# Moving the feed-forward's residual buffers into the output weights' first quarters, on eight NeuronCores

## The chip, the cores and the metric

The program runs on the 8 cores of one Trainium2 chip. Each core computes two of the sixteen sequences and exchanges nothing with the others. The metric is the device time of the slowest core in microseconds. The kernel before was timed three times: median 2872.76 us, from 2852.21 to 2951.41 us.

## The reference

The input is x of shape (16, 2048, 2048) in float32. One layer is computed, in two residual steps:

- x = x + attention(layernorm(x)): 16 heads of 128, causal, with a linear position bias per head, then the output projection with Wo.
- x = x + ffn(layernorm(x)): a dense 2048 x 2048 product with W plus a bias b, and to it a low-rank part. For each token, eight gate logits are formed, the two largest are kept and put through a softmax, and the gated sum of two of eight rank-16 updates (lora_A, lora_B) is added.

So for each token: out = x2 + layernorm(x2) W^T + b + sum over the two chosen experts of gate * (layernorm(x2) A^T) B^T, where x2 is the value after attention.

## The kernel before

A core handles one sequence (s = 0, then s = 1) after the other. The 2048 tokens are 16 rows of 128; the 2048 columns of a result are 4 quarters of 512. The parts of a sequence that the change touches are these.

**Output projection, "b units".** 64 units in order b = 0 to 63, row i = b // 4, quarter og = b % 4. A unit is 16 matmuls of 128 x 512 into one of two PSUM banks (`b_matmul`, L873). The eight first units are mixed into the last attention head. VectorE adds the residual chunk xc that SyncE (SP) loaded (`b_evict`, L675), and takes the layer norm's statistics (L637, L643). After the fourth quarter of a row, ScalarE asks for the row to be saved to memory as x2 (L618), and writes the normalised row in bf16 to `xm0` or `xm1` (`norm`, L567); SP then has it transposed by DMA into `zT` (`second_transpose`, L339).

**Feed-forward, "c units".** 64 units, 16 matmuls each (L891) and a 17th that adds the low-rank part (L897). The order is groups of four rows: quarter 0 of rows 0 to 3, then quarter 1, and so on (`c_unit`). SP reads the chunk of x2 back into one of eight buffers (`cx0` to `cx7`, for the last 16 units `dx0` to `dx7`), GpSimd (POOL) adds the bias `fbx` to it (`add_bias`, L436), VectorE adds the PSUM bank (`c_evict`, L686), ScalarE has it stored (L627). A unit can start when the unit two before it has been evicted, so at the start of the feed-forward the third unit (c = 2) waits for the first eviction.

**Low-rank rows.** Beside the units, `XA_AT` and `WT_AT` place the low-rank work by a unit's number u (b units are 0 to 63, c units 64 to 127): the product with lora_A and the gate's weights for row i (16 matmuls of 136 columns, L912), and the turned, gated product (L918). After each fourth row `gates` runs some twenty small VectorE operations (L700 to L766) with one exponential on ScalarE between them (L594), ahead of that unit's eviction.

**Where things lie.** `wo`, the output projection's weights, fills a 64 KB region as four quarters, one for each og. Unit 60 is the last that reads quarter 0, unit 61 the last of quarter 1, unit 62 of quarter 2, unit 63 of quarter 3. Before the change the bias `fbx` lies in quarter 2 and the eight chunk buffers in quarter 3. Quarters 2 and 3 of the feed-forward's weights `wf` lie over `x2r0`, `x2r1`, `xm0`, `xm1` and the xc buffers, and can be loaded only when the last row's x2 is saved and its transposition has landed; the first half of `wf` comes earlier (L465).

**Order.** Each engine works through its own list in order, and so does each engine's issue of DMAs. SP's list at the change is: the four fb pieces (L383), chunks 0 to 3 (L393), transposition of row 14, transposition of row 15, chunks 4 and on. POOL's list is: bias adds 0 to 3, quarter 2 of `wf`, adds 4 and 5, quarter 3, adds 6 and on. ScalarE's list is: per row save and norm, then the stores of c units.

Of the kernel before, what the change touches and what calls it, by code (L numbers as in the profile page):

```python
# [121 lines left out]
def unit_b(s, b):  # L122

    return NU * s + NGR + b
# [41 lines left out]

XA_AT = {max(13, 4 * _i + 11): _i for _i in range(NT)}
WT_AT = {(82 + _i % 4 if _i >= 12 else 16 * (_i // 4) + 26 + _i % 4): _i for _i in range(NT)}  # L170

# [19 lines left out]
class Sems:  # L193
# [1 line left out]
             "rcp", "zn", "zx0", "zx1", "zx2", "ones", "bn", "st", "lnv", "rs", "neg", "nmr", "ap",  # L195
             "tp_mm", "tp_cp",
             "xq0", "xq1", "xt0", "xt1", "xs0", "xs1", "xr0", "xr1", "xr2", "xr3",
             "mt0", "mt1", "xa_mm", "gate", "gexp", "wx", "wt_mm", "wt_cp", "cst", "cstb", "lag", "fbx", "fbz", "fba",
             "xl0", "xl1", "xl2", "xl3", "xc0", "xc1", "xc2", "xc3", "x2s0", "x2s1",
             "wob", "wfb", "wv", "wq", "wk", "bt",  # L200
             "wol0", "wol1", "wol2", "wol3", "wfl0", "wfl1", "wfl2", "wfl3",
# [20 lines left out]
def build_program():  # L222
# [15 lines left out]
    with es:  # L238
# [3 lines left out]
        def sbuf(name, cols, dt):  # L242
# [3 lines left out]

        B.update(overlay(
            nc, es, "X_", 65536, [("xnT", 4 * NDC * 512, BF16)], [("wo", 4 * NDC * 512, BF16)],
            [("X2", 2 * NDC * 512, BF16), ("fbx", D, F32), ("X3", NDC * 256, BF16)]
            + [(f"cx{i}", 512, F32) for i in range(8)]))  # L250


        B.update(overlay(
# [55 lines left out]
def sync_program(e, B, D_, S):  # L309
# [32 lines left out]
    for s in range(NSEQ):  # L342
# [31 lines left out]
        for b in range(12, NB):  # L374
            load_residual(s, b)
            if b == 12 or b % 4 == 1:
                second_transpose(s, (b - 9) // 4)
        for c in range(NB):
            i, og = c_unit(c)
            if c == 0:  # L380
                e.wait_ge(S["pp_mm"], unit_b(s, NB))
                for q in range(4):
                    e.dma_start(B["fbx"][:, q * 512:(q + 1) * 512],  # L383
                                D_["fb"].ap()[:, q * 512:(q + 1) * 512]).then_inc(S["fbx"], 16)
            if c == 32:
                e.wait_ge(S["pp_mm"], unit_c(s, 16))
                e.dma_start(B["fbz"][:, :], D_["fb"].ap()).then_inc(S["fbz"], 16)
            if c == 48:
                e.wait_ge(S["pp_mm"], unit_c(s, 32))
            if c >= 8:  # L390
                e.wait_ge(S[f"os{c % 8}"], 16 * (8 * s + c // 8))
            e.wait_ge(S[f"x2s{i % 2}"], 16 * (8 * s + i // 2 + 1))
            e.dma_start(c_chunk(B, c), D_["x2"].ap()[s][i][:, og * 512:(og + 1) * 512]  # L393
                        ).then_inc(S[f"cc{c % 8}"], 16)
            if c == 3:
                second_transpose(s, 14)
                second_transpose(s, 15)
    for b in range(8):
        e.wait_ge(S[f"os{b}"], 16 * 16)

# [26 lines left out]
def add_bias(e, s, c, B, S):  # L427

    i, og = c_unit(c)
    fb = B["fbx" if c < 48 else "fbz"]  # L430
    e.wait_ge(S[f"cc{c % 8}"], 16 * (8 * s + c // 8 + 1))
    if c == 0:
        e.wait_ge(S["fbx"], 64 * (s + 1))
    if c == 48:
        e.wait_ge(S["fbz"], 16 * (s + 1))
    e.tensor_tensor(c_chunk(B, c), c_chunk(B, c), fb[:, og * 512:(og + 1) * 512],  # L436
                    ALU.add).then_inc(S["fba"], 1)
# [9 lines left out]
def pool_program(e, B, D_, S):  # L447
# [8 lines left out]
    for s in range(NSEQ):  # L456
# [10 lines left out]
                        ).then_inc(S[f"wfl{k // 4}"], 16)  # L467
        for c in range(NB):
            add_bias(e, s, c, B, S)
            if c == 3:  # L470
                e.wait_ge(S["ap"], ln_second(s, NT - 1) + 1)
                for b in range(2):
                    e.wait_ge(S[f"x2s{b}"], 16 * (8 * s + 8))
                load_quarter(e, B["wf"], D_["wfb"], 2, S["wfl2"])
            if c == 5:
                for b in range(2):
                    e.wait_ge(S[f"mt{b}"], 16 * (8 * s + 8))
                e.wait_ge(S["pp_ev"], unit_b(s, NB))
                load_quarter(e, B["wf"], D_["wfb"], 3, S["wfl3"])
            if s == 0 and c in (20, 30):  # L480
                for b in range(2):
                    e.wait_ge(S[f"xs{b}"], 16 * 8)
                q = (c - 20) // 10
                load_quarter(e, B["xnT"], D_["xr"], q, S[f"xr{q}"])
            if s == 0 and c == 55:
                for b in range(8):
                    e.wait_ge(S[f"os{b}"], 16 * 6)
                e.wait_ge(S["fba"], 48)
                load_quarter(e, B["xnT"], D_["xr"], 2, S["xr2"])
                load_quarter(e, B["xnT"], D_["xr"], 3, S["xr3"])  # L490
            if s == 0 and c == 59:
                e.wait_ge(S["pp_mm"], unit_c(0, 52))
                load_first_weights(e, B, D_, S)
# [103 lines left out]
def scalar_program(e, B, D_, S):  # L597
# [5 lines left out]
    for s in range(NSEQ):  # L603
# [8 lines left out]
            if s == 0:  # L612
                next_norm(e, sp, B, S)
        for i in range(NT):
            if i in (5, 9, 13):
                gate_exp(e, s, i // 4 - 1, B, S)
            e.wait_ge(S["pp_ev"], unit_b(s, 4 * i + 3) + 1)
            e.dma_start(D_["x2"].ap()[s][i], B[f"x2r{i % 2}"][:, :]).then_inc(S[f"x2s{i % 2}"], 16)  # L618
            if i >= 2:
                e.wait_ge(S[f"mt{i % 2}"], 16 * (8 * s + i // 2))  # L620
            norm(e, ln_second(s, i), B[f"x2r{i % 2}"], B[f"xm{i % 2}"], B, S)
        for c in range(NB):
            if c == 7:
                gate_exp(e, s, 3, B, S)
            i, og = c_unit(c)
            e.wait_ge(S["pp_ev"], unit_c(s, c) + 1)
# [477 lines left out]
```

## Time and profile before

| what | value |
|---|---|
| median of 3 runs | 2872.76 us |
| profiled execution | 2864.74 us |
| its span, slowest core (core 4) | 2863.2 us |
| the other cores' spans | 2837.0 to 2859.5 us |
| mean granted TensorE clock | 0.986 to 0.990 |
| PE busy on core 4 | 2729.3 us (95%) |
| DVE, ACT, POOL busy | 1535.5, 1030.0, 418.1 us |

PE is TensorE's matmul, PEld its weight load, DVE VectorE, ACT ScalarE, POOL GpSimd, SP SyncE. The profile is that of core 4, the slowest. An engine's idle time costs something only where the chain of waits that ended last runs through it; 85% of that chain is PE's own work.

### The profile page before, as it was taken

Reading aid. Unit: us, or ns where it says so; the run is one execution under the profiler, and the core shown is the slowest. Engines: PE = TensorE matmul, PEld = TensorE weight load, DVE = VectorE, ACT = ScalarE, POOL = GpSimd, SP = SyncE. Lnnn points to the kernel's source line nnn. Section 1 sums busy time; section 2 is a strip of 40 time slices with the busy share of each in tenths; the row PEclk is TensorE's granted clock in tenths of the full one; section 3 lists DMA queues with packets and bytes.
Section 4 is the critical chain, followed back from the end, with each engine's and each line's share of the span. In section 5 each row is a group of like instructions: output and inputs, shape, how many; then the busy total and the mean of one; then the engine's idle time right before and its main releaser. Section 6 shows DMA issues by size and latency. Waiting matters only on the chain.

```text
span 2863.2 us, 56926 instructions; the slowest of 8 cores (2837.0 to 2863.2 us)
## 1 busy us (share of the span) xinstructions
PE 2729.3 (95%) x17752; PEld 1588.9 (55%) x18020; DVE 1535.5 (54%) x3560; ACT 1030.0 (36%) x2129; POOL 418.1 (15%) x844
## 2 busy tenths in 40 slices
PE   5899999999999899989999999999999988998999
PEld 4556666666664444434456666666666544444444
DVE  6566677766666644421124556666666664443211
ACT  4366665544444412200003554444444452121000
POOL 0011110111112100043311111001110120002332
PEclk9999999999999999999999999999999999999999
DMA  8446666655656487687632222222221257877653
GB/s 228 94 100 123 128 129 134 108 82 72 98 77 133 112 206 204 162 230 217 174 106 51 44 43 39 40 40 40 42 38 25 40 153 132 212 202 199 173 155 123
DMA packets 266528, 336.82 MB, mean 118 GB/s; under 512 B 180480, under 2 KB 180608, under 8 KB 255744
## 3 DMA queue, kind: packets, MB, share of 16 engines
q1 hardware_dynamic: 214976, 155.35, 24.9%
q0 software_dynamic: 28224, 110.70, 20.6%
q10 hardware_dynamic: 23040, 67.12, 6.3%
q8 instruction: 158, 2.59, 0.4%
q14 instruction: 130, 1.06, 0.2%
HBM read 284.41 MB, written 92.27 MB: 132 GB/s over the span
## 4 chain that ended last, share of the span: by engine, by line
PE 85%; DVE 5%; DMA 5%; issue 3%; SPq 1%; ACT 1%; POOL 1%; DVEq 0%; another core or an unknown queue 0%; ACTq 0%; POOLq 0%
PE pp L950 29%; PE pp L946 15%; PE pp L891 14%; PE pp L873 12%; PE pz L1004 7%; PE ps L1017 5%; PE pp L897 1%; PE pz L912 1%; DMA zTt<-xm1t 1%; DMA wvt<-wv 1%; DMA xb1t<-x 1%; DVE bs1t L637 1%; SPq L339 1%; DMA zTt<-xm0t 1%; DMA cx5t<-x2d 0%
## 5 line engine op out<-in xcount | busy, mean ns | idle before, releaser
L946 PE MATMUL pp<-wvt,xnTt 128*128 128x256 bf16 x4096 | 513.0, 275 | 13.9 <-DMA wvt<-wv 10.1
L950 PE MATMUL pp<-xnTt,wqt 128*128 128x512 bf16 x2048 | 516.4, 379 | 8.0 <-DMA wqt<-wq 5.7
L950 PE MATMUL pp<-xnTt,wkt 128*128 128x512 bf16 x2048 | 516.4, 379 | 3.1
L891 PE MATMUL pp<-wft,zTt 128*128 128x512 bf16 x2010 | 467.1, 384 | 21.3 <-DVE cx0t L686 14.1
L873 PE MATMUL pp<-wot,zTt 128*128 128x512 bf16 x1996 | 456.9, 381 | 10.7 <-DVE x2r1t L675 4.5
L946 PEld LDWEIGHTS pp<-wvt,xnTt 128*128 128x128 bf16 x4096 | 400.1, 99 | 78.8 <-issue 11.8
L891 PEld LDWEIGHTS pp<-wft,zTt 128*128 128x128 bf16 x2048 | 201.6, 99 | 265.2 <-issue 31.1
L873 PEld LDWEIGHTS pp<-wot,zTt 128*128 128x128 bf16 x2048 | 198.7, 98 | 236.2 <-issue 15.5
L950 PEld LDWEIGHTS pp<-xnTt,wqt 128*128 128x128 bf16 x2048 | 198.8, 98 | 186.8 <-issue 6.3
L950 PEld LDWEIGHTS pp<-xnTt,wkt 128*128 128x128 bf16 x2048 | 198.6, 98 | 183.7
L833 DVE TENSOR_SCALAR sp1t<-ps 128x512 f32<-128x512 f32 (+3 forms) x384 | 220.9, 575 | 108.3 <-PE ps L1017 81.8
L833 DVE TENSOR_SCALAR sp0t<-ps 128x512 f32<-128x512 f32 (+3 forms) x384 | 221.0, 576 | 105.9 <-PE ps L1017 78.1
L833 DVE TENSOR_SCALAR sp2t<-ps 128x512 f32<-128x512 f32 (+3 forms) x384 | 221.1, 576 | 102.4 <-PE ps L1017 80.1
L609 ACT ACTIVATE pr0t<-sp0t,csttt 128x512 bf16<-128x512 f32 (+3 forms) x160 | 77.9, 524 | 348.7 <-DVE sp0t L833 342.2
L1017 PE MATMUL ps<-QT1t,KT1t 128*128 128x512 bf16 (+3 forms) x492 | 164.7, 335 | 1.3 <-DVE sp2t L833 1.1
L518 POOL TENSOR_SCALAR_AFFINE_SELECT pr0t<-pr0t 128x128 bf16<-128x128 bf16 x128 | 37.5, 293 | 869.2 <-ACT pr0t L609 869.2
L818 DVE RECIPROCAL zct<-pz 128x1 f32<-128x1 f32 x512 | 83.9, 164 | 146.6 <-PE pz L1004 140.6
L1017 PE MATMUL ps<-QT0t,KT0t 128*128 128x512 bf16 (+3 forms) x488 | 159.1, 326 | 0.2 <-DVE sp2t L833 0.2
L609 ACT ACTIVATE pr0t<-sp2t,csttt 128x512 bf16<-128x512 f32 (+3 forms) x140 | 71.6, 541 | 87.4 <-DVE sp2t L833 79.2
L609 ACT ACTIVATE pr0t<-sp1t,csttt 128x512 bf16<-128x512 f32 (+3 forms) x142 | 73.7, 550 | 80.2 <-DVE sp1t L833 75.2
L609 ACT ACTIVATE pr1t<-sp1t,csttt 128x512 bf16<-128x512 f32 (+4 forms) x152 | 73.9, 521 | 66.6 <-DVE sp1t L833 62.5
L609 ACT ACTIVATE pr1t<-sp2t,csttt 128x64 bf16<-128x64 f32 (+4 forms) x152 | 72.4, 511 | 69.6 <-DVE sp2t L833 64.6
(199 smaller groups left out, 2966.1 us busy)
## 6 DMA issues: line engine op xcount, KB each, us to landing
wvt<-wv POOLq DMA_DIRECT2D x16, 1024.0 KB, 10.0
wqt<-wq POOLq DMA_DIRECT2D x32, 512.0 KB, 5.9
wkt<-wk POOLq DMA_DIRECT2D x32, 512.0 KB, 6.3
wot<-wobd POOLq DMA_DIRECT2D x32, 512.0 KB, 7.9
x2d<-x2r0t ACTq DMA_DIRECT2D x16, 1024.0 KB, 6.1
x2d<-x2r1t ACTq DMA_DIRECT2D x16, 1024.0 KB, 7.0
wft<-wfbd POOLq DMA_DIRECT2D x32, 512.0 KB, 8.7
xq0t<-x SPq DMA_DIRECT2D x8, 1024.0 KB, 7.4
```

The costliest lines, as they stand in the source:

```text
L339: e.dma_start(transposed_out(B["zT"], i), B[f"xm{i % 2}"][:, :], transpose=True).then_inc(S[f"mt{i % 2}"], 16)
L518: e.affine_select(B[f"pr{sp % 4}"][:, 0:128], B[f"pr{sp % 4}"][:, 0:128], [[1, 128]], ALU.is_ge, fill, base=0, channel_multiplier=-1).then ...
L609: x = e.activation(B[f"pr{sp % 4}"][:, col:col + w], B[f"sp{sp % 3}"][:, col:col + w], AF.Exp, bias=B["cst"][:, bcol:bcol + 1])
L637: x = e.bn_stats(B["bs"][n % 2][:, 6 * k:6 * k + 6], src)
L818: e.reciprocal(B["zc"][:, qt % 4:qt % 4 + 1], B["pz"][qt % 4][:, 128:129]).then_inc(S["rcp"], 1)
L833: e.tensor_scalar(B[f"sp{t % 3}"][:, 0:w], B["ps"][t % 2][:, 0:w], 1024.0, -1024.0, ALU.min, ALU.max).then_inc(S["clip"], 1)
L873: r = e.matmul(B["pp"][g % 2][:, :], B["zT"][:, z:z + 128], B["wo"][:, og * 8192 + dc * 512:og * 8192 + (dc + 1) * 512], start=(dc == 0), ...
L891: e.matmul(pp[:, :], B["zT"][:, z:z + 128], B["wf"][:, og * 8192 + dc * 512:og * 8192 + (dc + 1) * 512], start=(dc == 0), stop=False)
L946: r = e.matmul(pp[:, 0:256], B["xnT"][:, o:o + 128], B["wv"][:, dc * 256:(dc + 1) * 256], start=(dc == 0), stop=(dc == NDC - 1))
L950: r = e.matmul(pp[:, :], B["w" + kind][:, dc * DH:(dc + 1) * DH], tokens, start=(dc == 0), stop=(dc == NDC - 1))
L1004: r = e.matmul(B["pz"][q % 4][:, 0:129], B[f"pr{sp % 4}"][:, (q - q0) * 128:(q - q0 + 1) * 128], va[:, col:col + 129], start=(c == max(0, ...
L1017: e.matmul(B["ps"][t % 2][:, 0:w], B[f"KT{h % 2}"][:, c * 128:(c + 1) * 128], B[f"QT{h % 2}"][:, q0 * 128:q0 * 128 + w], start=True, stop= ...
```

## The change

The eight chunk buffers `cx` now lie in quarter 0 of the output weights' region and the bias `fbx` in the first half of quarter 1. SP waits for unit 60 instead of the end of the b units before chunk 0, and for unit 61 before the bias. Row 14's transposition stands before the chunks, row 15's before chunk 4. The bias comes in four pieces with a semaphore each, the first after chunk 1, the three others after chunk 5. The low-rank rows move to u = 4i + 15 (before: max(13, 4i + 11)), the turned products of rows 0 to 11 move by four units as well, and ScalarE's exponentials with them. Quarters 2 and 3 of `wf` are asked for by ScalarE, ahead of its first store, and no longer by POOL. For the next sequence, quarters 2 and 3 of the transposed x are read back at adds 20 and 30 and quarters 0 and 1 at add 55 (before: the other way round).

```diff
-XA_AT = {max(13, 4 * _i + 11): _i for _i in range(NT)}
-WT_AT = {(82 + _i % 4 if _i >= 12 else 16 * (_i // 4) + 26 + _i % 4): _i for _i in range(NT)}
+XA_AT = {4 * _i + 15: _i for _i in range(NT)}
+WT_AT = {(82 + _i % 4 if _i >= 12 else 16 * (_i // 4) + 30 + _i % 4): _i for _i in range(NT)}
...
-            [("X2", 2 * NDC * 512, BF16), ("fbx", D, F32), ("X3", NDC * 256, BF16)]
-            + [(f"cx{i}", 512, F32) for i in range(8)]))
+            [(f"cx{i}", 512, F32) for i in range(8)] + [("fbx", D, F32)]))
...
+        second_transpose(s, 14)
         for c in range(NB):
             i, og = c_unit(c)
             if c == 0:
-                e.wait_ge(S["pp_mm"], unit_b(s, NB))
-                for q in range(4):
-                    e.dma_start(B["fbx"][:, q * 512:(q + 1) * 512],
-                                D_["fb"].ap()[:, q * 512:(q + 1) * 512]).then_inc(S["fbx"], 16)
+                e.wait_ge(S["pp_mm"], unit_b(s, NB - 4) + 1)
+            for q in {2: (0,), 6: (1, 2, 3)}.get(c, ()):
+                e.wait_ge(S["pp_mm"], unit_b(s, NB - 3) + 1)
+                e.dma_start(B["fbx"][:, q * 512:(q + 1) * 512],
+                            D_["fb"].ap()[:, q * 512:(q + 1) * 512]).then_inc(S[f"fbx{q}"], 16)
+            if c == 4:
+                second_transpose(s, 15)
...
-            if c == 3:
-                second_transpose(s, 14)
-                second_transpose(s, 15)
...
-    if c == 0:
-        e.wait_ge(S["fbx"], 64 * (s + 1))
+    if c < 16 and c % 4 == 0:
+        e.wait_ge(S[f"fbx{og}"], 16 * (s + 1))
...
-            if c == 3:
-                e.wait_ge(S["ap"], ln_second(s, NT - 1) + 1)
-                for b in range(2):
-                    e.wait_ge(S[f"x2s{b}"], 16 * (8 * s + 8))
-                load_quarter(e, B["wf"], D_["wfb"], 2, S["wfl2"])
-            if c == 5:
-                for b in range(2):
-                    e.wait_ge(S[f"mt{b}"], 16 * (8 * s + 8))
-                e.wait_ge(S["pp_ev"], unit_b(s, NB))
-                load_quarter(e, B["wf"], D_["wfb"], 3, S["wfl3"])
...
-                q = (c - 20) // 10
+                q = c // 10
...
-                load_quarter(e, B["xnT"], D_["xr"], 2, S["xr2"])
-                load_quarter(e, B["xnT"], D_["xr"], 3, S["xr3"])
+                load_quarter(e, B["xnT"], D_["xr"], 0, S["xr0"])
+                load_quarter(e, B["xnT"], D_["xr"], 1, S["xr1"])
...
-            if i in (5, 9, 13):
+            if i in (6, 10, 14):
                 gate_exp(e, s, i // 4 - 1, B, S)
...
+        for b in range(2):
+            e.wait_ge(S[f"x2s{b}"], 16 * (8 * s + 8))
+        e.wait_ge(S["ap"], ln_second(s, NT - 1) + 1)
+        load_quarter(e, B["wf"], D_["wfb"], 2, S["wfl2"])
+        for b in range(2):
+            e.wait_ge(S[f"mt{b}"], 16 * (8 * s + 8))
+        load_quarter(e, B["wf"], D_["wfb"], 3, S["wfl3"])
         for c in range(NB):
-            if c == 7:
+            if c == 11:
                 gate_exp(e, s, 3, B, S)
```

## Rows read from the trace of the kernel before

**Rows 1.** Groups by line, PE: count | busy us, mean ns | idle before, releasers.

```profile
L891 PE MATMUL pp<-wft,zTt 128*128 128x512 bf16 x2010 | 467.1, 384 | 21.3 <-DVE cx0t L686 14.1 <-DVE cx7t L686 5.5
L912 PE MATMUL pz<-lagtt,zTt 128*128 128x136 bf16 x512 | 37.3, 229 | 17.5 <-DMA zTt<-xm1t 11.7 <-DMA zTt<-xm0t 5.7
```

**Rows 2.** Timeline, PE: start us, length us, matmuls [idle before, releaser]; feed-forward's start.

```profile
1211.45 3.62 PE L891 MATMUL pp<-wft,zTt 128*128 128x512 bf16 x16
1226.71 6.09 PE L891 MATMUL pp<-wft,zTt 128*128 128x512 bf16 x15 [7.76 <-DVE cx0t L686]
2623.76 5.60 PE L891 MATMUL pp<-wft,zTt 128*128 128x512 bf16 x15 [6.30 <-DVE cx0t L686]
2668.57 3.62 PE L891 MATMUL pp<-wft,zTt 128*128 128x512 bf16 x16
2672.23 3.62 PE L891 MATMUL pp<-wft,zTt 128*128 128x512 bf16 x16
```

**Rows 3.** Stretches: busy us (xcount) of each engine, then PE clock, DMA share, GB/s.

```profile
1204.00:1208.00 4.00, 4.00 (x31) 2.32 (x31) 1.93 (x3) 0.00 (x0) 0.00 (x0) 1.00 0.00 0
1228.00:1232.00 4.00, 4.00 (x11) 1.47 (x10) 0.00 (x0) 0.00 (x0) 3.03 (x5) 0.50 1.30 155
```

**Rows 4.** Timeline, POOL, feed-forward's start of sequence 0.

```profile
1224.02 1.26 POOL L436 TENSOR_TENSOR cx0t<-cx0t,fbxt 128x512 f32<-128x512 f32 x1 [75.80 <-DMA cx0t<-x2d]
1228.89 2.14 POOL L443 DMA_DIRECT2D wft<-wfbd  x4
```

**Rows 5.** Timeline, SP's issues (length is issue time), same stretch.

```profile
1190.20 3.34 SPq L339 DMA_TRANSPOSE zTt<-xm1t  x1
1211.69 1.97 SPq L383 DMA_DIRECT2D fbxt<-fb  x4
1213.75 0.96 SPq L393 DMA_DIRECT2D cx0t<-x2d  x1
1217.10 8.74 SPq L339 DMA_TRANSPOSE zTt<-xm0t  x1
```

**Rows 6.** Timeline, output projection's units 13 to 16: PE, SP, DVE.

```profile
1016.91 1.97 PE L912 MATMUL pz<-lagtt,zTt 128*128 128x136 bf16 x16 [5.72 <-DMA zTt<-xm0t]
1026.50 1.11 PE L912 MATMUL pz<-lagtt,zTt 128*128 128x136 bf16 x16
2423.37 1.97 PE L912 MATMUL pz<-lagtt,zTt 128*128 128x136 bf16 x16 [11.71 <-DMA zTt<-xm1t]
1018.56 0.53 SPq L331 DMA_DIRECT2D xc2t<-x  x1
2414.58 1.12 SPq L331 DMA_DIRECT2D xc2t<-x  x1
2423.88 0.69 DVE L675 TENSOR_TENSOR x2r1t<-pp,xc2t 128x512 f32<-128x512 f32 x1 [14.01 <-DMA xc2t<-x]
```

**Rows 7.** Spans of the cores, the second slowest.

```profile
core 3: 2859.5 us, clock 0.987
```

**Rows 8.** Timeline, row 14's last eviction (DVE) and normalisation (ACT), sequence 0.

```profile
1196.91 0.69 DVE L675 TENSOR_TENSOR x2r0t<-pp,xc3t 128x512 f32<-128x512 f32 x1 [2.74 <-PE pp L873]
1200.24 2.10 ACT L567 ACTIVATE xm0t<-x2r0t,mv0t 128x2048 bf16<-128x2048 f32 x1
```

**Rows 9.** Timeline around two gate chains, units 23 and 71, sequence 1: DVE, PE.

```profile
2457.71 0.19 DVE L734 TENSOR_TENSOR gttt<-csttt,gttt 128x32 f32<-128x32 f32 x1
2648.12 1.23 DVE L734 TENSOR_TENSOR gttt<-csttt,gttt 128x32 f32<-128x32 f32 x1
2463.20 3.61 PE L873 MATMUL pp<-wot,zTt 128*128 128x512 bf16 x16 [0.64 <-DVE x2r1t L675]
2656.26 4.91 PE L891 MATMUL pp<-wft,zTt 128*128 128x512 bf16 x16 [2.99 <-DVE cx7t L686]
```

**Rows 10.** DMA issues, units 0 to 33, sequence 0: KB each, median us to landing.

```profile
xc1t<-x SPq DMA_DIRECT2D x10, 256.0 KB, 3.6
```

**Rows 11.** DMA issues, feed-forward's start, sequence 1.

```profile
wft<-wfbd POOLq DMA_DIRECT2D x8, 512.0 KB, 11.6
```

More of the change, by code:

```diff
@@ L197 @@
              "xq0", "xq1", "xt0", "xt1", "xs0", "xs1", "xr0", "xr1", "xr2", "xr3",
-             "mt0", "mt1", "xa_mm", "gate", "gexp", "wx", "wt_mm", "wt_cp", "cst", "cstb", "lag", "fbx", "fbz", "fba",
+             "mt0", "mt1", "xa_mm", "gate", "gexp", "wx", "wt_mm", "wt_cp", "cst", "cstb", "lag", "fbx0", "fbx1", "fbx2", "fbx3", "fbz", "fba",
              "xl0", "xl1", "xl2", "xl3", "xc0", "xc1", "xc2", "xc3", "x2s0", "x2s1",
```

## The prediction

> **What bounds the kernel now.** TensorE is busy for nearly the whole span, so I looked for the places where it stands idle and sorted them by what ended the wait. The groups by line give three that the change touches [rows 1]: the feed-forward's matmuls waited 14.1 us in total for the eviction of chunk 0 and 5.5 us for that of chunk 7, and the low-rank matmuls 17.5 us for transpositions. There are two sequences, so each is a sum of two places or so.
>
> The first place is the start of the feed-forward. Its first unit begins at 1211.45; two units run, and the third starts only after 7.76 us of idling in sequence 0 and 6.30 us in sequence 1 [rows 2]. A unit's 16 matmuls then take 6.09 and 5.60 us instead of 3.62, and the granted clock of 1228 to 1232 reads 0.50, the 1.2 GHz level, after that idling [rows 3]. Why does it wait? GpSimd's bias add for chunk 0 starts at 1224.02, released by the chunk's DMA [rows 4]. SP asked for that chunk at 1213.75, behind 1 MB of bias that it could ask for only at 1211.69, once the last output unit had freed the buffers [rows 5]. The DMA engines moved nothing from 1204 to 1208 and were full afterwards (share 1.30 at 1228 to 1232) [rows 3]. So the wait is one of late asking: bytes that could have moved in an empty stretch are queued in a full one.
>
> The second place is units 13 to 16 of the output projection. The low-rank rows 0 and 1 stand at units 13 and 15 and wait 5.72 us (sequence 0) and 11.71 us (sequence 1) for their transpositions [rows 6]. The slowest core sets the time, so I work on core 4; core 3 ends 3.7 us before it [rows 7].
>
> **The change, part by part.** The sum is made against the profiled execution, 2864.74 us: a span of 2863.2 and 1.5 around it. The median of the three runs stands 8.0 above that, the lowest 12.5 below.
>
> *Chunks and bias into quarters 0 and 1.* If chunk 0 is ready in time, the two waits go: 7.76 + 6.30 = 14.06. So does the slow unit after each: 6.09 - 3.62 = 2.47 and 5.60 - 3.62 = 1.98, together 4.45. That is -18.5 at most [rows 2].
>
> Is it ready? In the new order SP's transposition of row 14 comes first. Row 14's last eviction is at 1196.91 and its normalised row ready at 1200.24 + 2.10 = 1202.34 [rows 8]. The third gate chain now stands in unit 59, ahead of this eviction; at unit 23 such a chain made the unit after next wait 0.64 us [rows 9]. That unit would start about one unit (3.5) after the evicted one ends, and of this an eviction needs 0.69 [rows 8] and some 0.2 of waiting, so the eviction was 3.5 - 0.9 + 0.64 = 3.2 late. Row 14 is thus ready at about 1205.5. Its transposition costs 3.34 of SP's issue on a free queue [rows 5], so chunk 0 is asked for at about 1209, and chunk 1 and the first 256 KB of bias by 1210. A 256 KB load lands 3.6 us after its issue when the queue is calm [rows 10], and 1224.02 - 1213.75 = 10.3 when it was full [rows 4, 5]. Here half a megabyte of transposition stands ahead, but no bias: I take 6. So bias and chunk are there at 1216, the add of 1.26 ends at 1217.3, the eviction at 1218.2. TensorE wants it after two units of 2672.23 - 2668.57 = 3.66 [rows 2], counted from 1211.45 less the 1.0 of a low-rank row that leaves the output units: 1217.8. So a wait of about half a microsecond is left; with a landing time of 3.6 none, with 10.3 some 4.7 plus a slow unit, 7 in all per sequence.
>
> The second transposition is next in SP's list. It waits for row 15's norm, ready 1202.34 - 1196.91 = 5.4 after that row's last eviction [rows 8]; with 3.34 of issue and one of the landing times above, chunk 4 and its bias come 13 to 20 us into the feed-forward; TensorE wants chunk 4 evicted at 6 x 3.66 + 1 = 23. I put a total of 2 us per sequence for what is still late at chunks 0, 4 and 8: +4, bounds 0 and +14.
>
> *Low-rank rows four units later.* In sequence 1 the wait for row 1 goes, but the same queue holds another: residual chunk xc2 of unit 14 was asked for only at 2414.58, behind the transposition, and its eviction came at 2423.88 after 14.01 us [rows 6]. TensorE needs that for unit 16 in either kernel. Before, row 1 and unit 15 still ran after 2423.37, so unit 16 started near 2429; now it can start at 2424.7, with one row (1.0) still owed, and I count 0.5 for a slow unit: -2.8. In sequence 0 row 1 ran at 1026.50 and unit 16 after 1030.9; xc2, asked for at 1018.56, lets it start at about 1024.4; owed 1.0 and 0.5: -5.0. Together -7.8; bounds 0 (if a core without such a wait sets the end) and the whole 17.5 + 2 x (1.97 - 1.11) = 19.2.
>
> *Gate chains.* They keep their length. The last one moves from c = 7 to c = 11, where it again stands before an eviction. It cost 5.5 us of waiting in total [rows 1] and a slow unit after each (4.91 instead of 3.62 in sequence 1 [rows 9]). One of its operations took 1.23 there and 0.19 in the output units, where GpSimd has no adds [rows 9]. I take 0, bounds -8 (no add beside it) and +3. The Trainium skill's page "SBUF — State Buffer", section "Who interferes with whom", says that a VectorE instruction with two SBUF inputs and a GpSimd instruction that reads SBUF block each other; the two durations agree, and by it the new place costs as much as it meets adds.
>
> *Last weights asked for by ScalarE.* GpSimd loses two stretches of 2.14 us of issue, which nobody waited for, and asks no more at 1228.89 [rows 4]; ScalarE asks as soon as row 15 is saved. The price on ScalarE is that chunk 0's store waits behind it (a rival below). I take 0.
>
> *Rest.* Reading back quarters 0 and 1 last for the next sequence: at add 55 of 64 at least nine units, 33 us, are still to run, and a 512 KB piece lands in 11.6 us in the busiest stretch [rows 11]; 0. The four separate bias semaphores and the three later pieces: 0.
>
> Sum: -18.5 + 4 - 7.8 = -22.3; 2864.7 - 22.3 = **2842 us**.
>
> **The rivals.**
>
> *The wait moves to chunk 0's new place in the queue.* The chunk loads stand behind a transposition whose issue took 8.74 us of SP when the queue was full [rows 5]. If loads land after 10.3 us, 7 per sequence instead of 2 are left: +10 on the forecast, 2853. For it: the half-microsecond balance above. Against: the DMA engines are empty just then [rows 3].
>
> *More goes.* If xc2 too comes on time, the low-rank term is -19.2 and nothing is late at the chunks: 2864.7 - 18.5 - 19.2 = 2827. Against: the 14.01 us belong to xc2 itself [rows 6], and the change leaves its place.
>
> *Slower, by the stores.* ScalarE works in order: it now waits for both last transpositions, asks for 4 MB of weights, and only then stores chunk 0. SP may load chunk 8 only after that store. Row 15 is ready at 1217, its transposition issued by 1226 if that takes 8.74 again [rows 5]; quarter 3 follows, and its pieces at 11.6 [rows 11], or twice that behind quarter 2's, keep the queue until 1238 to 1250. A store and a load of 6 each and an add of 1.3 bring chunk 8 to 1251 to 1263. It is wanted at 1210.5 + 10 x 3.66 + 2 = 1249. At the late end that is 14 us and a slow unit of 2.5 per sequence, +33: 2875, slower than before. It decides when weights hold the store beyond about 1236. For it: full DMA engines after the start [rows 3]. Against: the transposition's 8.74 were spent in a full queue, and the bias and chunk loads that filled it now come earlier. The page "DMA: Bandwidth & Descriptors" of the Trainium skill, section "Queues, rings and completion order", says that an engine consumes one ring's descriptors in order and takes turns between rings. By it the store can't pass the weights, SP's loads can; no row here shows which.
>
> *Nothing to see.* Another wait on the slowest core takes the place, 2860 to 2866; the spread between cores (core 3 [rows 7]) comes from such waits.
>
> **How the numbers follow.** Forecast 0.52 (2832 to 2852 with its bounds), moved wait 0.22 (2853), more 0.12 (2827), stores 0.08 (2875), nothing 0.06. The range of 2822 to 2865 leaves out the stores and part of the last two. Two per cent, about what a measurement of this kernel can tell from no change, is 57 us; all the waits that the change touches, with their slow units, make less than that. So within 2% gets 0.96; 0.02 are left on either side for what no case here holds.
>
> **What would show it.** In the new profile the feed-forward's matmuls should have at most 1 to 3 us of idling before c = 2, with no slow unit after; chunk 0's add should start near the first unit's end; the low-rank matmuls should show no wait for a transposition, and the output matmuls a wait of 1 to 10 us for xc2's eviction in its place. Chunk 8's add should end before c = 9 does. I am wrong if chunk 0's add is released 5 us or more after the first unit's end, if TensorE waits at c = 10 for chunk 8, or if the wait at c = 11 grows.

## The result, and the profile after

The changed kernel took 2849.57 us in the median of 20 runs, the kernel before, run beside it, 2878.57 in 20; the ratio is 0.9942 with a 95% interval of 0.9914 to 0.9969. The two medians take in runs in which the cores of one die or of both had a lower granted clock and took longer; the ratio leaves such runs out on both sides, so it is not the medians' quotient. On the 2864.7 us of the profiled execution that is 16.6 us less (9 to 25). The forecast said 22.3 less.

The ratio follows the slowest of eight cores, and which core that is changes from run to run. For the terms I therefore also use two means over the eight cores: the span, over the runs that the ratio uses, against the same of the kernel before, and TensorE's idle time in the output projection and feed-forward of one profiled execution, added up from its timeline by what ended each wait. The spans' mean is 2846.7 before (21 runs in the first comparison) and 2836.5 after (16 runs, another comparison): -10.2. The waits' mean is 27.4 before and 22.4 after. The spans fall by more than the waits; for one thing, the slow unit behind a long wait counts in the span alone (4.45 us at c = 2 on core 4 before). The kernel before has itself a mean span between 2843.7 and 2848.2 in the four comparisons made, so a difference of spans across comparisons is uncertain by some 4 us.

The profile after is that of core 6, span 2868.6; cores 6 and 7 have a mean granted clock of 0.979 and 0.980 in this execution, the others 0.987 to 0.992; their spans are some 26 us above the mean of the others. So I read core 4, the core of the rows before. Its groups by line, which answer to [rows 1]:

```profile
L890 PE MATMUL pp<-wft,zTt 128*128 128x512 bf16 x2012 | 464.3, 382 | 18.0 <-DVE cx3t L685 8.1 <-DVE cx0t L685 3.7 <-DVE cx4t L685 2.5
L872 PE MATMUL pp<-wot,zTt 128*128 128x512 bf16 x1998 | 457.3, 382 | 32.0 <-DVE x2r1t L674 21.7 <-DVE x2r0t L674 4.2 <-issue 1.8
...
L911 PE MATMUL pz<-lagtt,zTt 128*128 128x136 bf16 x512 | 35.5, 223 | 0.1
```

The 14.1 us for chunk 0 and the 17.5 for the transpositions are gone. In their place stand cx3 (8.1, for chunk 11's eviction behind the gate chain; 5.5 for chunk 7's before), cx0 (3.7, now chunk 8's use of that buffer), cx4 (2.5) and, in the output projection, x2r1 (21.7). The 4.2 for x2r0 are the waits behind the six gate chains there; before, they stood under x2r1 (4.5).

The timeline of TensorE where the feed-forward starts, sequence 0 and then sequence 1, against [rows 2]:

```profile
1203.86 3.62 PE L890 MATMUL pp<-wft,zTt 128*128 128x512 bf16 x15
...
1211.25 3.62 PE L890 MATMUL pp<-wft,zTt 128*128 128x512 bf16 x16
...
1228.88 3.61 PE L890 MATMUL pp<-wft,zTt 128*128 128x512 bf16 x16 [1.84 <-DVE cx4t L685]
...
1244.82 3.61 PE L890 MATMUL pp<-wft,zTt 128*128 128x512 bf16 x16 [0.37 <-DVE cx0t L685]
...
1260.67 5.30 PE L890 MATMUL pp<-wft,zTt 128*128 128x512 bf16 x16 [3.74 <-DVE cx3t L685]
...
2604.03 3.62 PE L890 MATMUL pp<-wft,zTt 128*128 128x512 bf16 x15
...
2648.79 3.61 PE L890 MATMUL pp<-wft,zTt 128*128 128x512 bf16 x16 [3.37 <-DVE cx0t L685]
```

The first unit starts at 1203.86 and the third (1211.25) waits for nothing and runs at full speed. There are new, smaller waits at c = 6 (chunk 4), at c = 10 (chunk 8), and one of 3.74 us with a slow unit of 5.30 after it at c = 13, for chunk 11's eviction.

SP's issues and GpSimd's adds at the same place, against [rows 4, 5], and the window that had moved nothing [rows 3]:

```profile
1197.11 1.77 SPq L338 DMA_TRANSPOSE zTt<-xm0t  x1
1199.03 1.09 SPq L397 DMA_DIRECT2D cx0t<-x2d  x1
...
1200.71 0.39 SPq L385 DMA_DIRECT2D fbxt<-fb  x1
...
1209.43 2.81 SPq L338 DMA_TRANSPOSE zTt<-xm1t  x1
1212.68 0.33 SPq L397 DMA_DIRECT2D cx4t<-x2d  x1
...
1213.60 2.36 SPq L385 DMA_DIRECT2D fbxt<-fb  x3
...
1236.49 0.32 SPq L397 DMA_DIRECT2D cx0t<-x2d  x1
```

```profile
1205.73 1.27 POOL L437 TENSOR_TENSOR cx0t<-cx0t,fbxt 128x512 f32<-128x512 f32 x1 [65.21 <-DMA fbxt<-fb]
...
1226.56 1.26 POOL L437 TENSOR_TENSOR cx4t<-cx4t,fbxt 128x512 f32<-128x512 f32 x1 [15.89 <-DMA fbxt<-fb]
...
1242.50 1.27 POOL L437 TENSOR_TENSOR cx0t<-cx0t,fbxt 128x512 f32<-128x512 f32 x1 [5.23 <-DMA cx0t<-x2d]
```

```profile
1204.00:1208.00 4.00, 3.95 (x20) 1.82 (x19) 1.86 (x5) 1.60 (x5) 2.27 (x2) 1.00 0.99 388
```

Chunk 0 is asked for at 1199.03 and its bias piece at 1200.71; the add starts 5.0 us after that, with the DMA engines busy (0.99, 388 GB/s) where they stood still. Chunk 4's add waits for the second bias piece, 13 us after its issue at 1213.60. Its releaser is the bias in all 16 places (eight cores, two sequences).

### The profile page after: what moved, and what is told of

It reads as the page before. It is cut to its first block, busy times and chain, and to the rows that moved or that the text cites. A ratio compares the mean times of both kernels' runs of the same rounds, so it can differ in the third digit from the quotient of the medians.

```text
span 2868.6 us, 57206 instructions; the slowest of 8 cores (2829.7 to 2868.6 us)
## 1 busy us (share of the span) xinstructions
PE 2770.4 (97%) x18020; PEld 1597.3 (56%) x18020; DVE 1538.3 (54%) x3560; ACT 1030.5 (36%) x2129; POOL 407.4 (14%) x828
## 4 chain that ended last, share of the span: by engine, by line
PE 88%; DVE 4%; DMA 4%; issue 2%; ACT 1%; POOL 0%; ACTq 0%; DVEq 0%; SPq 0%; POOLq 0%
PE pp L949 30%; PE pp L945 15%; PE pp L872 14%; PE pp L890 13%; PE pz L1003 7%; PE ps L1016 7%; PE pp L896 1%; PE pz L911 1%; DMA wvt<-wv 1%; DVE bs1t L636 1%; DMA out<-cx0t 1%; DMA xb1t<-x 1%; DMA fbxt<-fb 1%; DMA wqt<-wq 0%; DVE x2r0t L674 0%
## 5 line engine op out<-in xcount | busy, mean ns | idle before, releaser
L945 PE MATMUL pp<-wvt,xnTt 128*128 128x256 bf16 x4096 | 520.3, 277 | 13.7 <-DMA wvt<-wv 13.6
L949 PE MATMUL pp<-xnTt,wqt 128*128 128x512 bf16 x2048 | 528.0, 386 | 5.5 <-DMA wqt<-wq 5.5
L949 PE MATMUL pp<-xnTt,wkt 128*128 128x512 bf16 x2048 | 525.1, 384 | 0.0
L1016 PE MATMUL ps<-QT1t,KT1t 128*128 128x512 bf16 (+3 forms) x584 | 200.5, 343 | 1.6 <-DVE sp2t L832 1.3
L1016 PE MATMUL ps<-QT0t,KT0t 128*128 128x512 bf16 (+3 forms) x568 | 191.6, 337 | 0.2 <-DVE sp2t L832 0.2
## 6 DMA issues: line engine op xcount, KB each, us to landing
wvt<-wv POOLq DMA_DIRECT2D x16, 1024.0 KB, 10.2
```

What stands on the lines that cost most here:

```text
L945: r = e.matmul(pp[:, 0:256], B["xnT"][:, o:o + 128], B["wv"][:, dc * 256:(dc + 1) * 256], start=(dc == 0), stop=(dc == NDC - 1))
L949: r = e.matmul(pp[:, :], B["w" + kind][:, dc * DH:(dc + 1) * DH], tokens, start=(dc == 0), stop=(dc == NDC - 1))
L1016: e.matmul(B["ps"][t % 2][:, 0:w], B[f"KT{h % 2}"][:, c * 128:(c + 1) * 128], B[f"QT{h % 2}"][:, q0 * 128:q0 * 128 + w], start=True, stop= ...
```

## The experiments

Twelve kernels ran. Waits and spans are the two means over cores explained above, the span as a difference to the kernel before, in the same comparison (e1 to e4, e5 to e8, e9 to e11 and e12 are one each; for the changed kernel it is the one across comparisons given above).

| kernel | waits, us | span, us | ratio (95%) |
|---|---|---|---|
| before | 27.4 | 0 | 1 |
| changed | 22.4 | -10.2 | 0.9942 (0.9914 to 0.9969) |
| e1 low-rank rows back | 12.7 | -17.5 | 0.9934 (0.9909 to 0.9959) |
| e2 weights by GpSimd | 21.8 | -9.2 | 0.9961 (0.9937 to 0.9984) |
| e3 low-rank rows alone | 30.9 | +6.4 | 1.0025 (0.9989 to 1.0062) |
| e4 buffers alone | 20.4 | -9.3 | 0.9981 (0.9963 to 0.9999) |
| e5 weights spread | 16.3 | -12.9 | 0.9949 (0.9933 to 0.9965) |
| e6 gates split | 8.4 | -22.2 | 0.9936 (0.9913 to 0.9959) |
| e7 residual first | 16.7 | -12.1 (one run) | none |
| e8 e5 + e6 + e7 | 8.2 | -24.4 | 0.9915 (0.9890 to 0.9940) |
| e9 e5 + e6 | 7.4 | -23.3 | 0.9907 (0.9874 to 0.9941) |
| e10 e9, low-rank rows back | 11.9 | -19.0 | 0.9927 (0.9899 to 0.9955) |
| e11 before, gates split | 18.3 | -11.2 | 0.9946 (0.9922 to 0.9970) |
| e12 e9, bias piece ahead | 3.1 | -27.2 | 0.9905 (0.9866 to 0.9944) |

Of e7 only one run can be compared, so it has no ratio.

**e1: the changed kernel with the low-rank rows and gate chains at their old units.**

```diff
-XA_AT = {4 * _i + 15: _i for _i in range(NT)}
+XA_AT = {max(13, 4 * _i + 11): _i for _i in range(NT)}
...
-            if i in (6, 10, 14):
+            if i in (5, 9, 13):
...
-            if c == 11:
+            if c == 7:
```

> The changed kernel with only the low-rank rows, their gate chains and the exponentials put back at their old units (13, 15, 19, ...; last chain at c = 7). What is compared is the mean over the 8 cores of TensorE's waits. In the changed kernel they are, in both sequences together: 7.5 us for chunk 3's eviction behind the last gate chain, 3.4 for chunk 4, 1.9 for chunk 0 (c = 8), 4.0 for xc2's eviction in the output projection. Theory: the last chain is long because a burst of bias adds, dammed up by the early weights, runs beside it at c = 8 to 15; at c = 7 adds are few, so that wait falls to 2 to 4 us; chunk 4's wait stays at 3 to 4. The old waits of the low-rank rows come back at about 4.6 and xc2's goes: no difference of more than 2 us there. Rival 1: a chain costs 7 to 8 us wherever it stands beside the feed-forward. Rival 2 (my forecast): moving the low-rank rows was worth 7.8 us on the slowest core, so this kernel is 5 to 8 us slower than the changed one.

Taking a part of the change back made the kernel no slower: the waits fell by 9.7 to 12.7 and the spans by 7.3. The chain at c = 7, which had cost 3.9 before, now costs 0.2, less than the 2 to 4 expected. The timelines of VectorE and GpSimd on e1's core 4 show why, the chain's operations beside the adds:

```profile
1236.69 0.19 DVE L725 TENSOR_REDUCE gttt<-gttt 128x4 f32<-128x32 f32 x1
...
1239.92 0.16 DVE L750 TENSOR_TENSOR gttt<-gttt 128x4 f32<-128x4 f32 x1
...
1242.52 0.68 DVE L685 TENSOR_TENSOR cx7t<-pp,cx7t 128x512 f32<-128x512 f32 x1
```

```profile
1233.32 1.26 POOL L437 TENSOR_TENSOR cx7t<-cx7t,fbxt 128x512 f32<-128x512 f32 x1 [0.39 <-DMA cx7t<-x2d]
1247.11 1.26 POOL L437 TENSOR_TENSOR cx0t<-cx0t,fbxt 128x512 f32<-128x512 f32 x1 [12.53 <-DMA cx0t<-x2d]
```

No add runs from 1234.6 to 1247.1. The chain falls into that gap: every operation takes 0.16 to 0.29 us, and chunk 7's eviction starts 5.8 us after the chain's first operation (1242.52 - 1236.69). In the changed kernel the same chain stands at c = 11, in the middle of the adds:

```profile
1249.97 0.19 DVE L725 TENSOR_REDUCE gttt<-gttt 128x4 f32<-128x32 f32 x1
1250.26 1.16 DVE L727 TENSOR_TENSOR gttt<-gttt 128x32 f32<-128x32 f32 x1
...
1251.82 0.19 DVE L731 TENSOR_REDUCE gttt<-gttt 128x4 f32<-128x32 f32 x1
1252.11 0.88 DVE L733 TENSOR_TENSOR gttt<-csttt,gttt 128x32 f32<-128x32 f32 x1
...
1254.56 0.89 DVE L747 TENSOR_TENSOR gttt<-csttt,gttt 128x32 f32<-128x32 f32 x1
1255.56 1.09 DVE L750 TENSOR_TENSOR gttt<-gttt 128x4 f32<-128x4 f32 x1
1257.05 0.82 DVE L752 TENSOR_SCALAR gttt<-gttt 128x4 f32<-128x4 f32 x1 [0.40 <-ACT gttt L585]
...
1259.73 0.68 DVE L685 TENSOR_TENSOR cx3t<-pp,cx3t 128x512 f32<-128x512 f32 x1
```

```profile
1250.11 1.26 POOL L437 TENSOR_TENSOR cx6t<-cx6t,fbxt 128x512 f32<-128x512 f32 x1
1251.68 1.26 POOL L437 TENSOR_TENSOR cx7t<-cx7t,fbxt 128x512 f32<-128x512 f32 x1 [0.30 <-DMA cx7t<-x2d]
1254.14 1.27 POOL L437 TENSOR_TENSOR cx0t<-cx0t,fbxt 128x512 f32<-128x512 f32 x1 [1.20 <-DMA cx0t<-x2d]
1255.37 1.26 POOL L437 TENSOR_TENSOR cx1t<-cx1t,fbxt 128x512 f32<-128x512 f32 x1
1256.59 1.26 POOL L437 TENSOR_TENSOR cx2t<-cx2t,fbxt 128x512 f32<-128x512 f32 x1
```

Five operations take 0.82 to 1.16 us, and each ends when an add does: 1250.26 + 1.16 = 1251.42 beside 1250.11 + 1.26 = 1251.37; 1252.99 beside 1252.94; 1255.45 beside 1255.41; 1256.65 beside 1256.63; 1257.87 beside 1257.85. A reduction, which has one input, passes through an add in 0.19 (1251.82). Chunk 11's eviction starts 9.8 us after the chain's first operation, 3.9 later than in e1, and the five operations took 3.9 longer than in e1. So here the neighbours decide, not the number of operations. In the kernel before the chain at c = 7 lay between the two (core 4, sequence 0):

```profile
1249.97 0.19 DVE L726 TENSOR_REDUCE gttt<-gttt 128x4 f32<-128x32 f32 x1
1250.26 0.81 DVE L728 TENSOR_TENSOR gttt<-gttt 128x32 f32<-128x32 f32 x1
...
1251.76 1.15 DVE L734 TENSOR_TENSOR gttt<-csttt,gttt 128x32 f32<-128x32 f32 x1
...
1254.77 1.04 DVE L751 TENSOR_TENSOR gttt<-gttt 128x4 f32<-128x4 f32 x1
...
1258.25 0.68 DVE L686 TENSOR_TENSOR cx7t<-pp,cx7t 128x512 f32<-128x512 f32 x1
```

That is three operations held and 8.3 us to the eviction. On the mean of all 16 places (eight cores, two sequences) it was 7.8 us with 2.2 operations above 0.6 us; in the changed kernel it is 9.8 with 4.6. The rule of the Trainium skill's page "SBUF — State Buffer", section "Who interferes with whom" that the prediction cites beside its 0 agrees with these rows: two-input operations wait an add out, reductions don't. The held L752 has one input and is no case of what is cited there.

**e2, e3, e4: who asks for the last weights; the low-rank rows alone; the buffers alone.** e2 is the changed kernel with the weights back in GpSimd's list and out of ScalarE's; e3 is the kernel before with only the lines that e1 takes back; e4 is e1 and e2 together.

```diff
 # e2, e4, in GpSimd's list behind add_bias(e, s, c, B, S)
+            if c == 3:
+                e.wait_ge(S["ap"], ln_second(s, NT - 1) + 1)
...
+                load_quarter(e, B["wf"], D_["wfb"], 2, S["wfl2"])
+            if c == 5:
...
+                load_quarter(e, B["wf"], D_["wfb"], 3, S["wfl3"])
```

> The changed kernel with only the last two quarters of the feed-forward's weights asked for by GpSimd again, behind adds 3 and 5. Theory: 4 MB asked for some 7 us into the feed-forward share the DMA engines with chunks 4 to 7 and their bias and hold them back; without that, chunk 4's wait falls from 3.4 us (mean over cores, both sequences) to under 1.5, chunk 8's from 1.9 to under 1, and the adds come spread out, so that the last gate chain's wait falls from 7.5 to about 4; ratio to before 0.990 to 0.993. Rival: chunk 4 is late because its bias stands behind row 15's transposition in SP's list; then its wait stays at 3 to 4 us and the ratio at 0.994; GpSimd's waits for the save and the transposition ahead of adds 4 and 6 may make it worse, 0.995 to 0.997.

> The kernel before with only the low-rank rows, gate chains and exponentials moved by four units. Theory: the wait for the low-rank rows (mean 4.6 us over the cores, 17.5 on the slowest) turns into one for xc2's eviction of nearly the same size (mean 3 to 4.5), and the last chain, at c = 11, costs 3 to 5 us because here no early weights dam up the adds; the start of the feed-forward keeps its 14 us. Ratio to before 0.998 to 1.001. Rival 1: the place c = 11 itself makes the chain's wait 7 to 8 us; ratio 1.000 to 1.003. Rival 2 (my forecast): 7.8 us less on the slowest core, ratio 0.996 to 0.998.

> The changed kernel with both put back: low-rank rows at their old units, weights asked for by GpSimd; what is left is the new place of chunks and bias, SP's new order and the swapped read-back. Theory: the 14 us for chunk 0 go with the slow unit after each, nothing new of more than 2 us comes at chunks 4 and 8, the chain at c = 7 costs 3 to 5 us: ratio 0.991 to 0.994, as good as the whole change or better. Rival: chunk 4 and the chain wait as in the changed kernel (3.4 and 7.5), ratio 0.995 to 0.997.

e3 says that the low-rank move by itself brings nothing and seems to cost time (+6.4 us of span; the ratio's interval holds 1): the wait for transpositions (4.6) turned into 1.8 for xc2 (x2r1), but the one behind the chain grew from 3.9 to 9.7, with no weights asked for earlier. So my idea that the early weights dam up the adds falls: e2 has the weights late and still waits 6.5 there. And c = 7 is no free place by itself: with GpSimd's weights (e4) the chain costs 5.6 there. The gap of e1 comes from the weights ahead of ScalarE's stores: chunk 8's buffer is free, and its load asked for, much later than in e4 (SP, core 4, e1 and then e4), where adds run on beside the chain.

```profile
1240.56 0.32 SPq L397 DMA_DIRECT2D cx0t<-x2d  x1
```

```profile
1218.97 0.76 SPq L397 DMA_DIRECT2D cx0t<-x2d  x1
```

e4 against e1 says that the change of asker is worth something: chunk 4's wait 6.5 against 2.7, chunk 7's 5.6 against 0.2, the span 8.2 more. With the low-rank rows moved (e2 against the changed kernel) chunk 4 shows it too, 6.3 against 3.4, but the span differs by 1.0 only, across comparisons, and the ratios' intervals overlap. e2's ratio lies where its rival had it, e4's above both of its ranges. Why GpSimd's asking delays chunk 4 stays open: there too the add is released by its bias piece in all 16 places of e2 and of e4, so it isn't GpSimd's own order.

**e5: the weights in eight pieces of 512 KB, each behind one of ScalarE's first eight stores.**

```diff
-        load_quarter(e, B["wf"], D_["wfb"], 2, S["wfl2"])
...
+            if c < 8:
...
+                q, k = 2 + c // 4, c % 4
+                e.dma_start(B["wf"][:, q * 8192 + k * 2048:q * 8192 + (k + 1) * 2048],
+                            D_["wfb"].ap()[q][:, k * 2048:(k + 1) * 2048]).then_inc(S[f"wfl{q}"], 16)
```

> The changed kernel with the last two quarters of the weights asked for by ScalarE one 512 KB piece behind each of the stores of c = 0 to 7, not all eight ahead of the first store. Theory: chunk 4 (mean wait over the cores 3.4 us) and chunk 8 (1.9) are late because 4 MB of weights and stores stand in the same full DMA engines; with one piece per unit both fall under 1 us each, and the last gate chain meets fewer adds at c = 8 to 15 (its wait 7.5 falls to 4 to 6). Ratio to before 0.989 to 0.992. Rival: chunk 4's bias is late because it stands behind row 15's transposition; its wait stays at 3 us, and later weights make TensorE wait for them at c = 8 or 12 by 1 to 3 us: 0.994 to 0.996.

The wait for chunk 8 (1.9) goes to 0.1, the one behind the chain from 7.5 to 5.1, chunk 4's stays (3.0), and chunk 6's grows from 0.4 to 1.5. On core 4 of the changed kernel ScalarE issues eight weight pieces from 1212.13 and stores chunk 0 at 1216.63, and SP's load of chunk 8 follows only at 1236.49 (above):

```profile
1212.13 4.42 ACTq L444 DMA_DIRECT2D wft<-wfbd  x8
1216.63 0.44 ACTq L626 DMA_DIRECT2D out<-cx0t  x1
```

In e5, ScalarE's and then SP's issue:

```profile
1212.44 0.40 ACTq L619 DMA_DIRECT2D out<-cx0t  x1
```

```profile
1221.33 0.54 SPq L397 DMA_DIRECT2D cx0t<-x2d  x1
```

From store to load it took 19.9 us behind the weights and 8.9 ahead of them. That is the mechanism of the prediction's rival "slower, by the stores", with its price far lower.

**e6: the gate chain in two halves.** The comparisons stay in their unit; what waits for ScalarE's exponential, and what follows, moves behind this unit's eviction, ahead of the next unit's.

```diff
         if XA_AT[u] % 4 == 3:
-            gates(e, s, XA_AT[u] // 4, B, S)
+            gates(e, s, XA_AT[u] // 4, B, S, 0)
+    if u - 1 in XA_AT and XA_AT[u - 1] % 4 == 3:
+        gates(e, s, XA_AT[u - 1] // 4, B, S, 1)
```

> The changed kernel with each gate chain cut in two at its exponential: the first twelve operations ahead of the unit's eviction as now, the rest ahead of the next unit's. Theory: the step of my forecast that failed is the gate chain (taken as 0): at c = 11 it holds back chunk 3's eviction for 7.5 us on the mean core, because it is longer than a unit and meets GpSimd's adds. Cut, neither half is longer than a unit: that wait falls under 2 us, the six waits of 0.6 to 1.0 in the output projection (4.2 in all) fall under 1, the slow units behind the chain go: 9 to 14 us less than the changed kernel, ratio to before 0.988 to 0.991. Rival: the wait is one for chunk 3's bias add, which the chain only hides; then chunk 3 keeps 4 to 7 us, and the ratio is 0.993 to 0.995.

The wait behind the chain falls from 7.5 to 0.25, and the 4.2 us that six such chains in the output projection cost go too. The span falls by 12.0 against the changed kernel (across comparisons), more than the whole change had brought. The ratio, 0.9936, does not reach the 0.988 to 0.991 expected: it follows the slowest core, and its interval holds the changed kernel's. The rival's mechanism falls all the same: it had chunk 3 keep 4 to 7 us.

**e7: three residual loads ahead of row 1's transposition in SP's list.**

```diff
-            if b == 12 or b % 4 == 1:
-                second_transpose(s, (b - 9) // 4)
+            if b in (12, 16) or (b % 4 == 1 and b > 16):
+                second_transpose(s, (b - 12) // 4 if b < 17 else (b - 9) // 4)
```

> The changed kernel with row 1's transposition three residual loads later in SP's list (behind those of units 14, 15 and 16). Theory: in the output projection the wait for xc2's eviction (mean 4.0 us, 21.7 on one core) belongs to a load that stands behind two transpositions on SP; loaded ahead of the second it is in time: that wait falls under 1 us on every core. On the median of the slowest core's time 2 to 5 us: ratio to before 0.992 to 0.9945. Rival: the DMA engines are too full there for any order; a wait of 3 us or more stays, now for xc2, xc3 or the low-rank rows.

What it is about, in the changed kernel's sequence 1 (core 4: TensorE, SP, VectorE), against [rows 6]:

```profile
2421.82 12.25 PE L872 MATMUL pp<-wot,zTt 128*128 128x512 bf16 x47 [18.76 <-DVE x2r1t L674]
```

```profile
2388.48 7.87 SPq L338 DMA_TRANSPOSE zTt<-xm1t  x1
2396.45 0.79 SPq L330 DMA_DIRECT2D xc2t<-x  x1
...
2406.26 14.62 SPq L338 DMA_TRANSPOSE zTt<-xm0t  x1
```

```profile
2419.26 0.69 DVE L674 TENSOR_TENSOR x2r1t<-pp,xc2t 128x512 f32<-128x512 f32 x1 [22.39 <-DMA xc2t<-x]
```

xc2 is asked for at 2396.45, behind a transposition of 7.87 us of issue, and its eviction, which its landing releases, starts 22.8 us later, 1.6 us before the next transposition's 14.62 us of issue end. In e7 core 4 has no such wait, and the mean for x2r1 falls from 3.95 to 0.47. But the kernels with the old order spread as widely by themselves, from 4.0 down to 0.4 (e12), and core 3 of e7 waits 6.8 us once for x2r0 instead, beside its gate chains. So e7 settles nothing on the order.

**e8: all three.**

> The changed kernel with all three: weights spread behind the stores, gate chains cut, residual loads ahead of row 1's transposition. Theory: the gains add, since they lie in different stretches: waits of the output projection and the feed-forward under 6 us on the mean core (22.4 in the changed kernel, 27.4 before), ratio to before 0.982 to 0.988. Rival: each gain is swallowed by the next full stretch of the DMA engines, 0.990 to 0.993.

8.2 us of waits are left (under 6 expected), of which 3.4 for x2r0 on four cores; the ratio, 0.9915, lies where the rival had it. On core 6 an xc2 asked for at 1029.65 was evicted only at 1051.55, while a transposition took 16.71 us to issue: with e7's order the wait seems to move a row on. So e9 leaves that order out, e10 asks what the low-rank move is worth without the chain's price, and e11 prices the chain in the kernel before.

> The changed kernel with the gate chain in two halves and the last weights in eight pieces of 512 KB behind the first stores; the order of SP's transpositions and residual loads as in the changed kernel. If the gains seen singly add up (mean waits per core of TensorE: 22.4 as changed, 8.4 with the split, 16.3 with the spread), the waits are 3 to 6 us, of them chunk 4 some 3 and the eviction of xc2 (x2r1) 1.5 to 4, no 3 us wait for x2r0, and the ratio is 0.989 to 0.992. Rival: the waits of 3.4 for x2r0 in the output projection of the run with all three edits come from the spread or the split and not from the other order of the transpositions; then they stand here too, total 8 or more, ratio 0.992 to 0.994.

> The same with the low-rank rows and gate chains at their old units. If the move of the low-rank rows is worth little by itself, once the chain no longer stalls, the waits are again 5 to 8 us: XA for transpositions 2 to 4.6 in place of the eviction of xc2, chunk 4 some 3, the chain at c = 7 under 0.5; ratio 0.989 to 0.993, within 0.002 of the kernel with the rows moved. Rival: the move is worth the 7.8 us per core that the prediction gave it; then this kernel is 0.0027 slower than that one and its wait for the transpositions is 4 or more above the other's wait for xc2.

> The kernel before with the gate chain in two halves alone. The chain's own price, without the chunks moved: the wait at c = 7 (mean 3.9 us per core) falls under 1, and most of the 4.5 for x2r1 in the output projection goes with it, so the waits go from 27.4 to 19 to 21 and the ratio is 0.996 to 0.998. Rival: the chain at c = 7 only stands where TensorE would wait anyway for GpSimd's adds that came late after chunk 0; then the 3.9 move to another chunk (cx4 to cx8), the total stays above 24 and the ratio is 0.999 to 1.001.

e9 waits 0.7 for x2r0, so the 3.4 seem to belong to the order; its 7.4 us of waits are a little above the 3 to 6 expected. e10 waits 3.6 for transpositions, e9 4.0 for xc2 (x2r1 and x2r0): in its own place the low-rank move gains nothing. The 4.3 us of span by which e9 is better stand in the feed-forward, at chunks 4, 6 and 7 (7.8 us of waits in e10, 2.7 at chunks 3, 4 and 6 in e9). Of the 7.8, 2.7 are chunk 7's, where under 0.5 was expected: at c = 7 the cut chain is not free.

e11, without any part of the change, is 11.2 us of span shorter than the kernel before, more than expected. Its groups by line, core 4:

```profile
L900 PE MATMUL pp<-wft,zTt 128*128 128x512 bf16 x2048 | 467.9, 382 | 19.8 <-DVE cx0t L686 16.7 <-DVE cx7t L686 1.8 <-DVE cx4t L686 0.8
L882 PE MATMUL pp<-wot,zTt 128*128 128x512 bf16 x2048 | 461.5, 381 | 3.1 <-issue 3.0
```

The chains' waits are nearly gone from both lines (cx7 1.8, x2r1 none), and chunk 0's is as long as ever. So the chains' stalls are a cost of their own, and a reordering of their operations removes about as much as the change did.

**e12: e9 with the second bias piece asked for ahead of row 15's transposition.**

```diff
-            for q in {2: (0,), 6: (1, 2, 3)}.get(c, ()):
+            for q in {2: (0,), 4: (1,), 6: (2, 3)}.get(c, ()):
```

> The changed kernel with the split gate chain and the spread weights, and the second quarter of the bias asked for right after chunk 3, ahead of row 15's transposition, instead of behind it with chunk 5. If chunk 4's add waits only for its bias piece (as the releasers say), that piece lands some 6 us after 1203, chunk 4's own landing (asked for near 1213, 5 to 8 us) becomes the last to come and is in time: the wait for cx4 (mean 1.7 us per core, 3 to 7 in the runs without the spread) falls under 0.7, the rest stays, total 5 to 7, ratio 0.988 to 0.992. Rival: the queue behind the transposition is what is slow, and chunk 4 lands as late as the bias did; then cx4 keeps 1.5 or more with DMA cx4t as releaser of the add, and the ratio stays within 0.001 of 0.9907.

Chunk 4's wait falls from 1.7 to 0.26; its add is now released by the chunk in all 16 places (SP, then GpSimd, core 4):

```profile
1200.09 0.37 SPq L385 DMA_DIRECT2D fbxt<-fb  x1
...
1212.27 0.51 SPq L397 DMA_DIRECT2D cx4t<-x2d  x1
```

```profile
1223.27 1.26 POOL L437 TENSOR_TENSOR cx4t<-cx4t,fbxt 128x512 f32<-128x512 f32 x1 [15.30 <-DMA cx4t<-x2d]
```

3.1 us of waits are left of 27.4. Only 1.4 of the 4.3 less than in e9 are chunk 4's; 2.9 are x2r1's, in a place that this edit does not touch. The span is 27.2 below the kernel before, 3.9 better than e9 in another comparison, no more than comparisons differ by; the two ratios can't be told apart. These two are the fastest of all, 0.9% under the kernel before, though their intervals reach that of the changed kernel.

## Why the prediction was right in part, and which steps failed

*Bound by late asking at the feed-forward's start: right.* Once asked for in the empty stretch, chunk 0 is in time on all eight cores, without a slow unit. It came even earlier than forecast: counted from the first unit's start, the add begins after 1.9 us (1205.73 - 1203.86) and not after 5.5 (1216 against 1210.45). By the same count row 14's transposition is issued 1.8 us earlier than forecast, and its issue took 1.77 instead of 3.34. The term, -18.5 + 4 = -14.5, reads -9.3 in the spans with the buffers alone (e4) and -17.5 with ScalarE asking for the weights (e1).

*What is still late (+4): right in kind, too small.* The forecast named chunks 4 and 8, and they came: 3.4 and 1.9 us per core over both sequences, 5.3 instead of 4, and more behind GpSimd's weights (6.5 for chunk 4 in e4). I had chunk 4 and its bias come 13 to 20 us into the feed-forward; on core 4 its add started after 22.7 (1226.56 - 1203.86), because the bias piece, two places behind the chunk in SP's list, took 13 us to land. Asked for earlier, it no longer holds the add (e12).

*Low-rank rows (-7.8): this term was mis-sized the most.* The wait that follows was named, the gain isn't there. No low-rank matmul waits for a transposition any more, and xc2's eviction comes next, as forecast. But it costs as much: per core 4.6 us for transpositions became 4.0 for xc2, -0.6 in place of -7.8. This is no accident of one kernel: the five kernels with the rows at their old units wait 2.1 to 4.6 us for transpositions (mean 3.1), the seven with the rows moved and the old order of loads 0.4 to 4.0 for x2r1 (mean 2.3). On core 4 of the profile the new wait (21.7) is above the one removed (17.5), and above the 1 to 10 us that I had named as its size. I took both waits from one execution of one core, where such waits change from execution to execution.

*Gate chains (0): this is the step whose mechanism failed.* "They keep their length" was wrong: the last chain takes 7.8 us at c = 7 before, 9.8 at c = 11 after, and 5.8 where no add runs beside it (e1, core 4). The wait behind the chain went from 3.9 to 7.5 per core: +3.6, above the bound of +3. I had both durations [rows 9] and did not ask how many of GpSimd's adds fall beside the chain at c = 11. It isn't the early chunk 0 that puts them there: without it (e3) 5.5 of the chain's operations are above 0.6 us, and the wait is 9.7. Split, the chain is harmless at c = 11 (e6: -12.0), and the low-rank move with its chains, +7.3 as made (changed kernel against e1), becomes -4.3 (e9 against e10).

*Weights by ScalarE (0): wrong in one pairing.* -8.2 (e4 to e1), -1.0 (e2 to the changed kernel). In waits the first is 7.7, and 5.4 of them are chunk 7's, behind the chain.

Taken apart in this order the spans give -9.3 (buffers) - 8.2 (asker) + 7.3 (low-rank rows with their chains) = -10.2, which adds up by construction. Forecast were -14.5, 0 and -7.8. In the other order the low-rank rows come to +0.1 (e4 to e2) and the asker to -1.0, so the parts depend on each other; -7.8 is found in neither. That the total came out on the forecast's side is luck in part: in the first order the asker, put at 0, made up for what the low-rank rows and their chains cost. The slowest core's 16.6 less is more than the mean's 10.2, and the interval holds both.

Of what would show me wrong, two came true: TensorE waits for chunk 8 (1.9 in the mean, 3.37 on core 4's sequence 1), and the wait at c = 11 grew. Of the rivals, "the wait moves to chunk 0" and "more goes" fell (chunk 0 is in time, xc2 is not), "nothing to see" is outside the interval, and "slower, by the stores" shows its mechanism at 1.9 us.

## What to carry to other kernels

When loads are moved, redraw the timeline of every engine that they release, and keep chains of small operations away from where a burst of another engine's work will now fall. A chain of tiny operations in front of an eviction can be cut at the point where it waits for another engine: here that took 12.0 us (e6) and 11.2 us (e11) off the mean span. And a small operand (here a 256 KB piece of the bias) belongs in the queue by when its first reader needs it, not with its siblings.

## What was not expected of the hardware

- A VectorE operation on 32 numbers a row takes 0.19 us, or until the end of GpSimd's add beside it, up to 1.23 [rows 9] where both inputs are in SBUF. An addition of a constant on 4 columns was held as well (L752: 0.82; it has one input).
- A transposition of the same size held SP for 1.77 us (1197.11) and for 14.62 (2406.26) on the same core. A 256 KB load asked for 10 us ahead of the second (xc2, 2396.45) was there for its eviction only at 2419.26, 22.8 us later. Whether the transposition held it back stays open (e7).
